# Depthwise convolution by patches on eight cores: one copy for the rows below and the corner, the last column scattered from a buffer, another order of the first loads

### Which function is being tuned?

```python
def f(x, dw_w, bn1_scale, bn1_bias, proj_w, proj_b, prototypes, gamma, expert_w, bn2_scale, bn2_bias):
    # x: (32, 256, 56, 56) f32, D = 64, E = 4
    residual = x
    y = lax.conv_general_dilated(x, dw_w, window_strides=(1, 1), padding=((1, 1), (1, 1)), feature_group_count=C,
                                 dimension_numbers=('NCHW', 'OIHW', 'NCHW'))       # depthwise 3x3
    y = relu(_batchnorm(y, bn1_scale, bn1_bias))                                   # over all images and pixels
    q = einsum('nchw,dc->ndhw', y, proj_w) + proj_b[None, :, None, None]
    dist2 = |q|^2 + |prototypes|^2 - 2 q.prototypes
    weights = softmax(-abs(gamma) * dist2, axis=1)
    expert_out = einsum('nchw,eoc->neohw', y, expert_w)
    mixed = einsum('neohw,nehw->nohw', expert_out, weights)
    return relu(_batchnorm(mixed, bn2_scale, bn2_bias) + residual)
```

### Which lines change?

The 36 outside positions get another order. The positions needed "beside" (the 4 of the corner of the patch and the 12 left ones, 16 partitions) come first in a source of 32 partitions, and its shifted copies lie so that the 32 "below" and the 16 corner rows are one stretch of 48 partitions, and their source (32 source rows, then the 16 "beside" rows) is one stretch too. One copy with the shift of a grid row then makes "below" and the corner together, from the already copied "beside" rows: still one copy by ScalarE for one channel and one by GpSimd for the other, over 48 partitions where there were 16. It waits for VectorE's copy, which covers 16 partitions where there were 32 and is cut into two, one for each channel. The two DMAs in each pair that brought the corner from x (18 KB each, GpSimd's queue) go; one of a single partition, for the last corner element, takes their place. The patch is loaded by two DMAs (48 and 16 partitions).

The last column lands as whole rows in a small buffer `edge`, and ScalarE and GpSimd copy it to its 32-wide places in x, a half each. The last row is loaded by two DMAs, and ScalarE issues one small DMA for each pair where it issued two. In SyncE's queue the loads of the last row and column stand behind the store of the convolution where they stood ahead of it. At the start, the tap placement matrix is loaded ahead of the first patch, ScalarE's queue issues the last rows and columns of the first two pairs, and the cleared stretches are the last grid row of 48 partitions and `edge` where they were 32 partitions in full.

```diff
--- before.py
+++ after.py
@@ -52,31 +52,36 @@
 BANK = 512
 
 
-TOP = [(r, c) for c in reversed(range(SIDE)) for r in range(HALO)]
+CORNER = [(r, c) for c in reversed(range(HALO)) for r in range(HALO)]
 LEFT = [(r, c) for c in range(HALO) for r in range(HALO, SIDE)]
+TOP = [(r, c) for c in reversed(range(HALO, SIDE)) for r in range(HALO)]
 INNER = [(r, c) for r in range(HALO, SIDE) for c in range(HALO, SIDE)]
 QUAD = P // 4
-BASE = TOP + LEFT + INNER
-SOURCE = BASE[:QUAD]
-BELOW_AT, BASE_AT, BESIDE_AT = 0, QUAD, 3 * QUAD
-CORNER_FROM, CORNER_AT, CORNER_STEP = len(TOP) - 4, QUAD // 2, 4
-UNUSED = (-1, -1)
-
-
-WINDOW = [(r + SIDE, c) for r, c in TOP] + [UNUSED] * (QUAD - CORNER_AT) + BASE + [(r, c + SIDE) for r, c in SOURCE]
-for _i, (_r, _c) in enumerate(TOP[CORNER_FROM:]):
-    WINDOW[CORNER_AT + _i * CORNER_STEP] = (_r + SIDE, _c + SIDE)
-LAST_ROW = slice(BELOW_AT, BELOW_AT + len(TOP), 2)
-LAST_COL = slice(SOURCE.index((0, 0)), SOURCE.index((SIDE - 1, 0)) + 1)
-BESIDE_LAST_COL = slice(BESIDE_AT + LAST_COL.start, BESIDE_AT + LAST_COL.stop)
-CORNER_LAST_ROW = slice(WINDOW.index((SIDE, SIDE + 1)), QUAD, 2 * CORNER_STEP)
-CORNER_LAST_COL = slice(WINDOW.index((SIDE, SIDE)), QUAD, CORNER_STEP)
-LAST_COL_ROWS = [r for r, c in SOURCE[LAST_COL]] + [r for r, c in WINDOW[CORNER_LAST_COL]]
-_USED = [w for w in WINDOW if w != UNUSED and max(w) < SIDE + HALO]
-assert len(WINDOW) == P and BELOW_AT + len(TOP) == CORNER_AT and len(BASE) == POS
+BESIDE_ROWS = len(CORNER) + len(LEFT)
+FREE_ROWS = QUAD - BESIDE_ROWS
+SPARE = QUAD - BESIDE_ROWS - len(TOP)
+SOURCE = CORNER + LEFT + TOP + INNER[:SPARE]
+BELOW_AT, CORNER_AT, SOURCE_AT, BESIDE_AT = 0, QUAD, 2 * QUAD, 3 * QUAD
+COPIED_ROWS = QUAD + BESIDE_ROWS
+FIRST_ROWS = FREE_ROWS + QUAD
+FIRST_AT, SECOND_AT = SOURCE_AT - FREE_ROWS, BESIDE_AT + BESIDE_ROWS
+BASE = INNER[SPARE:SPARE + FREE_ROWS] + SOURCE + INNER[SPARE + FREE_ROWS:]
+
+
+
+BESIDE = [(r, c + SIDE) for r, c in SOURCE[:BESIDE_ROWS]]
+WINDOW = [(r + SIDE, c) for r, c in SOURCE] + [(r + SIDE, c) for r, c in BESIDE] + BASE[:FIRST_ROWS] + BESIDE + BASE[FIRST_ROWS:]
+LAST_ROWS = [(slice(0, len(TOP) // 2), slice(BELOW_AT + BESIDE_ROWS, BELOW_AT + BESIDE_ROWS + len(TOP), 2)),
+             (slice(len(TOP) // 2, SIDE), slice(BELOW_AT, BELOW_AT + len(CORNER), 2))]
+CORNER_LAST_ROW = slice(CORNER_AT, CORNER_AT + len(CORNER), 2)
+BESIDE_LAST_COL = slice(WINDOW.index((0, SIDE)), WINDOW.index((0, SIDE)) + SIDE)
+LAST_CORNER = WINDOW.index((SIDE, SIDE))
+LAST_COL_ROWS = [r for r, c in WINDOW[BESIDE_LAST_COL]] + [SIDE]
+_USED = [w for w in WINDOW if max(w) < SIDE + HALO]
+assert len(WINDOW) == P and len(BASE) == POS and len(BASE) - FIRST_ROWS == FREE_ROWS
 assert set(_USED) == {(r, c) for r in range(SIDE + HALO) for c in range(SIDE + HALO)} and len(_USED) == len(set(_USED))
-assert WINDOW[LAST_ROW] == [(SIDE, c) for c in reversed(range(SIDE))] and all(c == 0 for r, c in SOURCE[LAST_COL])
-assert WINDOW[CORNER_LAST_ROW] == [(SIDE, SIDE + 1), (SIDE, SIDE)] and all(c == SIDE for r, c in WINDOW[CORNER_LAST_COL])
+assert [w for _, rows in LAST_ROWS for w in WINDOW[rows]] == [(SIDE, c) for c in reversed(range(SIDE))]
+assert WINDOW[CORNER_LAST_ROW] == [(SIDE, SIDE + 1), (SIDE, SIDE)] and WINDOW[BESIDE_LAST_COL] == [(r, SIDE) for r in range(SIDE)]
 
 TERMS = 3
 ROW_GROUPS = 4
@@ -138,6 +143,8 @@
 RESID_KEPT = (PAIRS - KEPT_FIRST) * KEPT
 assert CV_SLOTS * G * TILES * P <= RING and RING_SLOTS * PIECE <= RING and RESID_KEPT + STAGE_SLOTS * 24 <= R_SLOTS * PIECE
 assert sum(BANK_TILES) == PIECE_TILES and max(BANK_TILES) * OWN <= BANK and PAIRS % FLUSHES == KEPT_FIRST % FLUSH_PAIRS == 0
+EDGE_SIZE = X_SLOTS * G * GRID * N
+assert KEPT_AT + KEPT_SIZE + EDGE_SIZE <= ARENA
 assert TILE_FROM[-1] == ALL_TILES and SENT_TILES * P == POS * SENT
 
 
@@ -166,6 +173,8 @@
         x_rows = x_all.rearrange("p (s y q) -> p s y q", s=X_SLOTS, q=GRID_ROW)
         place = arena[:, TAPS_SIZE + X_SIZE:KEPT_AT].bitcast(bf16).rearrange("p (i k) -> p i k", k=P)
         kept_first = arena[:, KEPT_AT:KEPT_AT + KEPT_SIZE].rearrange("p (c q) -> p c q", q=KEPT)
+        edge = (arena[:, KEPT_AT + KEPT_SIZE:KEPT_AT + KEPT_SIZE + EDGE_SIZE]
+                .rearrange("p (s y n) -> p s y n", s=X_SLOTS, n=N))
         mixed = arena[:, PROD_SIZE:LATE_AT]
         mixture = mixed.rearrange("p (t o) -> p t o", o=OWN)
         SQ_AT = TILES * EXPERT_COLS
@@ -276,6 +285,8 @@
         cleared, cleared_pool, below_copied = sem("outside_cleared"), sem("outside_cleared_by_pool"), sem("below_copied")
         below_copied_pool = sem("below_copied_by_pool")
         beside_copied = sem("beside_copied")
+        edge_in = [sem(f"last_column_loaded{i}") for i in range(X_SLOTS)]
+        edge_copied, edge_copied_pool = sem("last_column_copied"), sem("last_column_copied_by_pool")
         conv_done, conv_kept, conv_measured = sem("conv_done"), sem("conv_kept"), sem("conv_measured")
         conv_out = [sem(f"conv_stored{i}") for i in range(STAGE_SLOTS)]
         aggregated, averages, centred = sem("aggregated"), sem("averages"), sem("centred")
@@ -291,7 +302,7 @@
         out_stored = sem("out_stored")
 
         N_PARAMS = 10
-        HALO_LOADS, CORNER_LOADS = 16 * 4, 16 * 2
+        PATCH_LOADS, HALO_LOADS = 16 * 2, 16 * 3
 
         def wait_cleared(engine, p):
 
@@ -300,25 +311,26 @@
             elif p < X_SLOTS:
                 engine.wait_ge(cleared_pool, p + 1 - X_SLOTS // 2)
 
-        def load_corner(queue, p):
+        def load_last_corner(queue, p):
 
             s = p % X_SLOTS
-            for h in range(2):
-                queue.dma_start(x_rows[CORNER_AT:QUAD:CORNER_STEP, s, h * GRID:(h + 1) * GRID - 1, 0:GRID_ROW - N],
-                             x[p, CORNER_FROM:len(TOP), h].rearrange("o (y q) -> o y q", q=GRID_ROW)[:, 1:, N:]
-                             ).then_inc(corner_in[s], 16)
-
-        def load_corner_ends(queue, p):
-
-            s, across = p % X_SLOTS, len(TOP) // 2
-            queue.dma_start(x_ring[CORNER_LAST_ROW, s, :, DOWN:COLS - N], x_last_row[p, across - 2:across, :, N:]).then_inc(halo_in[s], 16)
-            queue.dma_start(x_rows[CORNER_LAST_COL, s, :, GRID_ROW - N:], x_last_col[p, SIDE:]).then_inc(halo_in[s], 16)
+            queue.dma_start(x_ring[LAST_CORNER:LAST_CORNER + 1, s, :, COLS - N:],
+                            x_last_col[p, SIDE:].rearrange("o (h y) n -> o h y n", h=G)[:, :, GRID - 1]).then_inc(corner_in[s], 16)
+
+        def load_corner_row(queue, p):
+
+            s, across = p % X_SLOTS, SIDE - HALO
+            queue.dma_start(x_ring[CORNER_LAST_ROW, s, :, DOWN:COLS - N], x_last_row[p, across:, :, N:]).then_inc(halo_in[s], 16)
 
         def load_last(queue, p):
 
             s = p % X_SLOTS
-            queue.dma_start(x_ring[LAST_ROW, s, :, DOWN:], x_last_row[p]).then_inc(halo_in[s], 16)
-            queue.dma_start(x_rows[BESIDE_LAST_COL, s, :, GRID_ROW - N:], x_last_col[p, 0:SIDE]).then_inc(halo_in[s], 16)
+            for given, rows in LAST_ROWS:
+                queue.dma_start(x_ring[rows, s, :, DOWN:], x_last_row[p, given]).then_inc(halo_in[s], 16)
+            queue.dma_start(edge[BESIDE_LAST_COL, s], x_last_col[p, 0:SIDE]).then_inc(edge_in[s], 16)
+
+        def own_rows(h):
+            return slice(h * GRID, (h + 1) * GRID)
 
         block = ctx.enter_context(nc.Block())
 
@@ -326,18 +338,19 @@
         def _(sp):
             def load_patch(p):
 
-                sp.dma_start(x_ring[BASE_AT:BESIDE_AT, p % X_SLOTS], x[p]).then_inc(patch_in[p % X_SLOTS], 16)
+                s = p % X_SLOTS
+                sp.dma_start(x_ring[FIRST_AT:BESIDE_AT, s], x[p, 0:FIRST_ROWS]).then_inc(patch_in[s], 16)
+                sp.dma_start(x_ring[SECOND_AT:P, s], x[p, FIRST_ROWS:]).then_inc(patch_in[s], 16)
 
             sp.dma_start(tap_rows, taps).then_inc(taps_in, 16)
             sp.dma_start(masks[:, :], term_masks).then_inc(taps_in, 16)
-            load_patch(0)
             sp.dma_start(place, taps_place).then_inc(place_in, 16)
-            for p in range(1, X_SLOTS):
+            for p in range(X_SLOTS):
                 load_patch(p)
-            for p in range(X_SLOTS):
+            for p in range(AHEAD, X_SLOTS):
                 wait_cleared(sp, p)
-                load_corner_ends(sp, p)
                 load_last(sp, p)
+                load_corner_row(sp, p)
             with nc.allow_non_contiguous_dma(reason="small parameters, once"):
                 sp.dma_start(proj_rows[:, :], proj).then_inc(params_in, 16)
                 sp.dma_start(proto_d[:, :], protoT).then_inc(params_in, 16)
@@ -356,9 +369,10 @@
                 if p + X_SLOTS < PAIRS:
                     sp.wait_ge(conv_done, p + 1)
                     load_patch(p + X_SLOTS)
-                    load_last(sp, p + X_SLOTS)
                 sp.wait_ge(conv_kept, p + 1)
                 sp.dma_start(conv[p], stage[:, p % STAGE_SLOTS, 0:SENT]).then_inc(conv_out[p % STAGE_SLOTS], 16)
+                if p + X_SLOTS < PAIRS:
```

(58 more changed lines are left out.)

### What does the profiler show before the change?

One profiled execution on the slowest core, in us unless ns is written; L12 is line 12 of the kernel. 1 busy time (PEld: TensorE's weight loads), 2 busy tenths in 40 slices (PEclk: granted clock), 3 DMA queues, 4 the chain that ended last, 5 costly groups with the idle time before them and its releaser, 6 DMA issues.

```text
span 1304.1 us, 18136 instructions; the slowest of 8 cores (1280.6 to 1304.1 us)
## 1 busy us (share of the span) xinstructions
PE 1013.3 (78%) x6344; PEld 741.1 (57%) x6344; DVE 1031.6 (79%) x2058; ACT 718.4 (55%) x744; POOL 587.9 (45%) x532
## 2 busy tenths in 40 slices
PE   3667667667667667666659999999999999999066
PEld 1233322333223223322239999999999999999033
DVE  7777777777777777777766787789988889898997
ACT  3455655565555555565555556666555566655024
POOL 7687878887877787887730000000000000000567
PEclk9888888988888988888979999999999999999578
DMA  6999999999999999999958888866666666554538
GB/s 177 312 295 322 309 335 299 317 325 321 314 311 295 307 296 293 338 324 303 334 203 256 267 267 268 274 223 236 209 204 220 226 221 210 198 194 132 220 107 337
DMA packets 110361, 345.44 MB, mean 265 GB/s; under 512 B 35712, under 2 KB 55360, under 8 KB 102080
## 3 DMA queue, kind: packets, MB, share of 16 engines
q1 hardware_dynamic: 97616, 338.66, 78.8%
q0 software_dynamic: 8192, 4.81, 1.8%
q10 hardware_dynamic: 4464, 0.83, 0.3%
HBM read 228.56 MB, written 115.61 MB: 264 GB/s over the span
## 4 chain that ended last, share of the span: by engine, by line
PE 47%; DMA 34%; POOL 7%; ACT 3%; DVE 3%; issue 3%; POOLq 2%; SPq 1%; ACTq 1%; DVEq 0%
PE psum L478 36%; DMA taps_x_kept_then_mixture<-in_x 30%; PE psum L446 11%; POOL taps_x_kept_then_mixture L526 3%; DMA n_conv_then_y_then_x_own<-conv_scratch 2%; POOLq L153 2%; ACT n_conv_then_y_then_x_own L580 2%; POOL taps_x_kept_then_mixture L551 1%; POOL ept_and_stats_then_x_own L551 1%; DMA taps_x_kept_then_mixture<-in_x_last_col 1%; POOL n_conv_then_y_then_x_own L551 1%; DVE taps_x_kept_then_mixture L778 1%; ACT taps_x_kept_then_mixture L560 1%; ACTq L315 1%; ACT n_conv_then_y_then_x_own L599 0%
## 5 line engine op out<-in xcount | busy, mean ns | idle before, releaser
L446 PE MATMUL psum<-taps_x_kept_then_mixture 128*64 128x392 f32 x2048 | 430.6, 570 | 211.7 <-POOL taps_x_kept_then_mixture L526 104.5
L478 PE MATMUL psum<-xperts_projection_linear,n_conv_then_y_then_x_own 128*128 128x196 f32 x3136 | 525.3, 330 | 7.0 <-ACT n_conv_then_y_then_x_own L599 6.8
L478 PEld LDWEIGHTS psum<-xperts_projection_linear,n_conv_then_y_then_x_own 128*128 128x128 f32 x3136 | 521.6, 191 | 10.5 <-ACT n_conv_then_y_then_x_own L599 5.4
L446 PEld LDWEIGHTS psum<-taps_x_kept_then_mixture 128*64 128x64 f32 x2048 | 183.4, 155 | 419.2 <-issue 316.7
L526 POOL COPY taps_x_kept_then_mixture<-taps_x_kept_then_mixture 16x1344 f32<-16x1344 f32 x128 | 321.2, 2509 | 121.4 <-DMA taps_x_kept_then_mixture<-in_x 120.5
L666 DVE COPY taps_x_kept_then_mixture<-taps_x_kept_then_mixture 32x2688 f32<-32x2688 f32 x128 | 204.8, 1601 | 148.6 <-DMA taps_x_kept_then_mixture<-in_x 148.4
L551 POOL TENSOR_TENSOR ept_and_stats_then_x_own<-ept_and_stats_then_x_own,affine 128x1568 f32<-128x1568 f32 x4 | 38.7, 9689 | 564.6 <-DVE affine L728 552.4
L560 ACT ACTIVATE taps_x_kept_then_mixture<-taps_x_kept_then_mixture 16x1344 f32<-16x1344 f32 x128 | 169.2, 1322 | 201.9 <-DMA taps_x_kept_then_mixture<-in_x 201.6
L704 DVE BATCH_NORM_STATS2 ept_and_stats_then_x_own<-n_conv_then_y_then_x_own 128x6 f32<-128x392 f32 x512 | 252.3, 556 | 10.9 <-ACT n_conv_then_y_then_x_own L580 7.0
L599 ACT ACTIVATE n_conv_then_y_then_x_own<-n_conv_then_y_then_x_own,affine 128x1024 f32<-128x1024 f32 (+1 forms) x198 | 232.0, 1219 | 12.7 <-DMA n_conv_then_y_then_x_own<-conv_scratch 12.5
L580 ACT ACTIVATE n_conv_then_y_then_x_own<-psum 128x1568 f32<-128x1568 f32 x128 | 188.7, 1474 | 46.3 <-PE psum L446 40.3
(11 more groups left out here) (108 smaller groups left out, 463.9 us busy)
## 6 DMA issues: line engine op xcount, KB each, us to landing
taps_x_kept_then_mixture<-in_x SPq DMA_DIRECT2D x128, 784.0 KB, 13.7
conv_scratch<-n_conv_then_y_then_x_own SPq DMA_DIRECT2D x128, 688.0 KB, 13.6
n_conv_then_y_then_x_own<-conv_scratch SPq DMA_DIRECT2D x85, 1024.0 KB, 5.9
out<-taps_x_kept_then_mixture SPq DMA_DIRECT2D x16, 784.0 KB, 4.3
n_conv_then_y_then_x_own<-conv_of_last_columns SPq DMA_DIRECT2D x12, 1024.0 KB, 5.3
conv_of_last_columns<-taps_x_kept_then_mixture SPq DMA_DIRECT2D x11, 768.0 KB, 9.0
ept_and_stats_then_x_own<-in_x_own SPq DMA_DIRECT2D x7, 784.0 KB, 6.7
taps_x_kept_then_mixture<-in_x POOLq DMA_DIRECT2D x256, 18.0 KB, 6.5
```

Of the source, the lines that this page charges most:

```text
L446: done = nc.tensor.matmul(psum[p % 2][h * POS:(h + 1) * POS, j * BANK:j * BANK + SUB], taps_at[:, block % 2, 2 * (p % BLOCK_PAIRS) + h, :] ...
L478: done = nc.tensor.matmul(unit_psum(u)[:, t, 0:COLUMNS], y[:, u % CV_SLOTS, g, t * P:(t + 1) * P], weights[:, g, :], start=g == 0, stop=g ...
```

### How long did it take before?

| | before |
|---|---|
| median of 3 runs | 1304.82 us (1299.6 to 1305.37) |
| the profiled execution, its own time | 1305.88 us |
| its span (slowest core, core 6) | 1304.1 us |
| spans of the eight cores | 1280.6 to 1304.1 us |
| granted TensorE clock, core 6 (share of full speed) | 0.918 |
| busy shares of the span: PE, DVE, ACT, POOL | 78%, 79%, 55%, 45% |
| HBM read, written (one core) | 228.56 MB, 115.61 MB |

### What was expected?

The prediction took the convolution as bound by the DMA; about 21 us less DMA work and about 2 us from the start, with added latency costing nothing, gave 1282 us, range 1260 to 1306 (faster 0.73, same 0.14, slower 0.13).

### Did it help?

New time over old: 1.0342, so slower.

| | before | changed |
|---|---|---|
| median of 5 runs | 1305.37 us (1299.6 to 1307.59) | 1350.49 us (1345.07 to 1370.19) |
| ratio | | 1.0342, 95% interval 1.0303 to 1.038 |
| first matmul of the convolution, median of eight cores | 20.3 us | 19.0 us |
| convolution, from its first to its last matmul (difference of the medians of eight cores) | 632.9 us | 674.7 us |

The changed kernel is slower by 45 us. Of these, 42 us lie in the convolution (674.7 - 632.9); a pair of channels costs 5.27 us where it cost 4.94 (the length of the convolution over 128 pairs).

A forecast was written before the change was run, and what follows sets the result against it.

The forecast's parts named there:

- The convolution is bound by the DMA: Convolution, 100 to 600 us: DMA engines busy nine tenths or more of nearly every slice, a pair costing 5.05 us.
- The change takes 0.26 us of DMA work out of each pair, I take 21 us: Convolution's DMA: corner loads (0.19 us) and small last-column packets (0.07) go from each pair; 21 us taken for gain.
- the count of DMA time: Convolution's DMA: 0.26 us less DMA time in each pair, 33 us over 128 pairs.
- the count of bytes: Convolution's DMA: if bytes set the pace, about 40 of 1,585 KB go, 2.6%, or 17 us.
- Added is latency, not throughput: Each pair: GpSimd's copy waits for half of VectorE's 1.55 us; last column lands behind the store, costs a small copy.
- Some 3 us more in the loop of four slots shortens the queue, no more: Patch loads: 13.7 us from issue to landing is mostly queueing, so 3 us more in the 20.2 us loop costs nothing.
- The strongest way to the other side: the last column lands late, 1317 us: Slot loop becomes the bound behind more issues in one queue, each pair 0.1 us more, 1317 us; slower overall given 0.13.
- GpSimd's own sum hardly moves: GpSimd in each pair: one DMA issue less and one small copy more, so its total time hardly changes.
- The start gives about 2 us: Kernel start: two memsets of 2.70 us shrink and the tap matrix comes earlier, about 2 us gained.

### Why was the prediction wrong?

**What sets the measured outcome.** The change lands the patch in partitions 48 to 95 and 112 to 127, where it had been 32 to 95. In the new set, 80 to 95 and 112 to 127 hold 32 rows that sit 32 partitions apart in the upper half, and no row of the patch lands at 32 to 47. The mean DMA packet of a patch row took 806 ns instead of 683, a store's 241 instead of 215, and the bytes moved per second in the convolution fell from 314 to 296 GB/s (core 6 in both), with the DMA engines busy in nine tenths or more of nearly every slice. With only the 16 doubled rows moved to 32 to 47, the convolution went from 674.7 to 613.0 us, and the kernel from 1350.5 to 1302.4 us in spite of a start delayed by 17.8 us; over 112 pairs in the middle, which the start hardly touches, the same move took the time from 589.7 to 540.2 us. With the 16 rows left at 112 to 127 and the 48 moved to 32 to 79, so that no such pair exists, the convolution took 620.6 us; with the 16 rows at 16 to 31, which makes such a pair with 48 to 63, it took 734.9 us. So the landing place of the patch is the cause. What about the place costs the time is shown less fully: the placements order themselves by whether two groups of 16 rows lie 32 partitions apart within the same half, but the two with the long convolution (674.7 and 734.9 us) are also those with no row of the patch at 32 to 47, and no run parts these two readings.

The Trainium skill, page "SBUF — State Buffer", section "Door 1: The DMA port swizzle (why [64,N] ≈ [32,N])", states that a partition and the one 32 above it in the same half of the 128 are served by the same one of 16 DMA ports. By that rule the traces agree in every sign: four rows to a port in the placements with 613 to 633 us, eight rows on four of the ports in those with 675 and 735 us. By the page's 27.2 GB/s for a port, eight rows of 12,544 bytes take about 3.7 us of a pair, an estimate below the 5.27 us measured, so the patch alone wouldn't bind. The stores read 5,504 bytes from each of the port's eight partitions too, by the same figure 1.6 us more, an estimate of 5.3 us together, near the 5.27 measured; whether loads and stores share a port's rate no run here shows. The placements with 675 and 735 us have equally many doubled rows and differ by 60 us, so a sum of this kind is not the whole account.

**"The convolution is bound by the DMA": right.** Between 100 and 600 us the DMA engines stayed at nine tenths and more in every slice of the changed kernel and in all but two of the 40 slices of the kernel with the 16 rows at 32 to 47. With the 16 rows at 16 to 31 they fell to seven or eight tenths in five of 40 slices.

**"The change takes 0.26 us of DMA work out of each pair, I take 21 us": right, once the landing place is put back.** With all else of the change in place and the patch again in 32 to 95, the convolution took 613.0 us against 632.9 before, 19.9 us less. That the number fits so well is partly luck: the count of DMA time gave 33 us and the count of bytes 17 (40 of 1,585 KB is 2.5% and not 2.6, so 16), and the 21 between them rested on no row. The corner loads had held 21.1 us of engine time, the 128-byte packets 14.9, and they are gone. The copy that makes the corner was left at 32 partitions in these runs, but its time doesn't depend on that (1301 ns at 32 partitions, 1305 at 48).

**"Added is latency, not throughput": the step that failed.** It looked at what waits for what, and at how many bytes and packets move, and took the rate at which a byte lands as given. The change of layout took rows of the patch off partitions 32 to 47 and put them at 112 to 127, and that was a change of throughput. The forecast put this term at nothing without a reason. It measured 62 us of convolution (674.7 - 613.0; by the 112 pairs in the middle 49.5 us, which is 57 us for 128), three times what the rest of the change earns.

**"Some 3 us more in the loop of four slots shortens the queue, no more": right within a few us.** The last column behind the store, the added small copy and the copy that waits for VectorE's are all in the kernel whose convolution took 613.0 us. Putting the last column's load ahead of the store again made no measurable difference to the changed kernel (1352.6 us) and at most a few us with the patch in its old place (1291.4 against 1294.8 us).

**"The strongest way to the other side: the last column lands late, 1317 us": the wrong rival.** The prediction gave this as the way to a slower kernel. Slower it was, but by another cause and by 45 us instead of 12. The chain of waits seemed to confirm it (27% of the span in the last column's load), but with the load ahead of the store this share was 4%, the patch's 28%, and the time the same; and the kernel with the 16 rows at 32 to 47 still had 17% there.

**"GpSimd's own sum hardly moves": wrong.** Its large copy fell from 2576 to 1305 ns, and the kernel was slower all the same.

**"The start gives about 2 us": 1.3 us**, from 20.3 to 19.0 us for the first matmul of the convolution.

### What carries over to other kernels?

When a kernel is bound by its DMA and a change moves where tiles land, compare the partitions before and after, not just bytes and packets: with 64 rows in 32 to 95 the convolution took 613 us, and with 16 of them moved so that they lie 32 partitions above others in the same half it took 62 us more. When the DMA engines are full, the chain of waits can name one load or another by their order alone; rate (GB/s at a busy share of one) and the mean duration of packets of one size tell whether the transfers are late or slow.

### What did the runs show of the hardware that was not expected?

- The landing place of the patch changed the duration of transfers in the other direction too: stores of 5,504 bytes from all 128 partitions took 215 ns in the kernel before, 241 ns in the changed one and 251 ns with the rows at 16 to 31. With the patch back at 32 to 95 they took 226 ns by two loads and 216 ns by one.
- Between 100 and 600 us, 56% of the patch's packets took under 500 ns in the kernel before and 9% in the changed one. With the patch at 32 to 95 it was 30% by two loads and 53% by one, at the same length of the convolution (613.0 us): so the two loads changed the packets but not the time.
- The two conflicting placements differ by 60 us of convolution (674.7 and 734.9) with the same number of doubled rows. This stays open.
- GpSimd's copy of 1344 elements takes 1305 ns when it runs after VectorE's copy and took 2576 ns when it started some 0.1 us after VectorE's copy of 1553 ns. With the order of the loads put back, so that it starts while VectorE's second half still runs, it took 1659 ns (core 5). The Trainium skill, page "SBUF — State Buffer", section "Who interferes with whom", states that a VectorE copy of this kind and a GpSimd instruction exclude each other for the whole of an instruction. The three durations agree with that in direction but not in full: shut out until VectorE's copy ends, GpSimd's would take about 2.75 and 2.0 us (estimates: 1.305 us and the rest of VectorE's copy, 1.45 and 0.7 us), and it took 2.58 and 1.66 us.
